# Routed tiles with the expert's gate and up weights as stationary operand, and an earlier order of the steps at the end of the layer

## The edit

Four things are done at once. (1) The routed gate and up weights get a place of their own (over buffers of the first attention), and are loaded once the first attention's last group has been through it. (2) ScalarE copies the tile's expert's weights, 128x512, to one of three fixed places, and these are the stationary operand of four products whose moving operand is the turned record tile, so that the activation comes out turned already; the turn of the activation on TensorE and its copy on ScalarE go. (3) The down product has two banks, gate and up three, and the ring of record tiles 15 places for 12. (4) The second last group's steps at the end of the main loop stand a beat or so earlier, its scatters partly later, the first table is in two parts ahead of the last normalisation's reciprocal, the last sequence's PV products stand ahead of the tiles, and the steps woven into the tiles stand one tile earlier.

```diff
-    RING = 12
+    RING = 15
@@
+        rt_gu = s1_work[:, 0:E * 2 * I]          # over xin, hkv, attn, hw, hb
-        rt_gu = qT[:].rearrange("p a k n -> p (a k n)")
@@
-        act4 = V[:, 0, 0:2 * I].rearrange("p (a b) -> p a b", a=2)
-        act4T = V[:, 0, 2 * I:4 * I].rearrange("p (a b) -> p a b", a=2)
+        act4 = V[:, 0, 0:3 * I].rearrange("p (a b) -> p a b", a=3)
+
+        w4 = [qT[:, 0].rearrange("p k n -> p (k n)")[:, 2 * I * r:2 * I * (r + 1)] for r in range(3)]
@@
-        MOVED = {(NG - 2, "normalise"): (L6 + 1, 0), (NG - 2, "turn h"): (L6 + 1, 1),
...
+        LATE = {(L6, 3): ("normalise",), (L6 + 1, 0): ("turn h", "copy h^T", "h^T low"),
+                (L6 + 1, 1): ("logits", "score", "route"),
+                (L6 + 1, 2): ("rank", "rows", "gate and up 0", "tanh 0", "activate 0"),
+                (L6 + 1, 3): ("gate and up 1", "tanh 1", "activate 1", "record"),
+                (L6 + 2, 0): ("down", "shared"), (L6 + 2, 2): ("scatter 0", "scatter 1"), (L6 + 3, 0): ("scatter 2", "scatter 3")}
@@
-        TABLE_STEPS = (8, 9, 11)
-        END_STEPS = range(9, 9 + E)
+        TABLE_STEPS = (7, 8, 10)
+        END_STEPS = range(8, 8 + E)
@@
-        gu_bank = [bank[2], r1.bank(("PV", B - 1, 0))]
-        at_bank = [r1.bank(("PV", B - 1, 1)), r1.bank(("out", B - 1))]
+        gu_bank = [bank[2], r1.bank(("PV", B - 1, 0)), r1.bank(("PV", B - 1, 1))]
+        down_bank = [bank[1], r1.bank(("out", B - 1))]
@@ sync
-            sp.wait_ge(s_ready, 4 * B)
+            sp.wait_ge(*r2.made((NG - 1, 10)))
+            sp.wait_ge(x1_in, NG)
...
+            sp.wait_ge(s_ready, 4 * (B - 2))     # ahead of the down weights alone
@@ vector, main loop
+                    if (n, b) == (B - 2, 0):
+                        dve.wait_ge(*r2.freed((NG - 2, "k")))
+                        first_table()
                     for g, step in steps_at(DVE_F, F_AT, n, b):
...
-                    if (n, b) == (B - 2, 3):
-                        dve.wait_ge(*r2.freed((NG - 2, "k")))
-                        first_table()
+                    if (n, b) == (B - 2, 2):
+                        fill_first_table()
@@ scalar, tiles
+            def copy_weights(j):
+                if j >= 3:
+
+                    act.wait_ge(gu_ready, j - 2)
+                if j == ROUND1:
+                    act.wait_ge(table, TABLE_2)
+                half, i = (0, j) if j < ROUND1 else (1, j - ROUND1)
+                e = act.value_load(exp_tab[0:1, half, i:i + 1], min_val=0, max_val=E - 1)
+                nc.scalar.copy(w4[j % 3], rt_gu[:, bass.ds(e * (2 * I), 2 * I)]).then_inc(w4_in, 1)
...
+                if j + 1 < TILES:
+                    copy_weights(j + 1)
...
-                if 0 <= j - 2 < TILES:
-                    act.wait_ge(at_ready, j - 1)
-                    if j >= 4:
-                        act.wait_ge(dn_ready, j - 3)
-                    nc.scalar.copy(act4T[:, j % 2], at_bank[j % 2][:, 0:I]).then_inc(at_copied, 1)
@@ tensor, tiles
+            prob_v(B - 1, 0)
+            prob_v(B - 1, 1)
             for j in range(TILES + 3):
+                if j == 1:
+                    out_product(B - 1)
...
-                    pe.matmul(gu_bank[(j - 1) % 2][:], recT[:, (j - 1) % 2], rt_gu[:, bass.ds(e * (2 * I), 2 * I)],
-                              start=True, stop=True).then_inc(gu_ready, 1)
+                    pe.wait_ge(w4_in, j)
+                    if j > 3:
+
+                        pe.wait_ge(act_done, j - 3)
+                    for c in range(2 * I // P):
+                        last = pe.matmul(gu_bank[(j - 1) % 3][:, c * P:(c + 1) * P], w4[(j - 1) % 3][:, c * P:(c + 1) * P],
+                                         recT[:, (j - 1) % 2], start=True, stop=True)
+                    last.then_inc(gu_ready, 1)
...
-                    for h in range(I // P):
-                        last = pe.transpose(at_bank[j % 2][:, h * P:(h + 1) * P],
-                                            act4[:, j % 2, h * P:(h + 1) * P], ident[:])
-                    last.then_inc(at_ready, 1)
...
-                        last = pe.matmul(bank[1][:, 0:D], act4T[:, (j - 3) % 2, h * P:(h + 1) * P],
+                        last = pe.matmul(down_bank[(j - 3) % 2][:, 0:D], act4[:, j % 3, h * P:(h + 1) * P],
                                          rt_dn[:, bass.ds(e * I + h * P, P)], start=(h == 0),
                                          stop=(h == I // P - 1))
```

More of the change, by code:

```diff
@@ L114, in decoder_layer @@
         xwo = sb("xwo", [P, NK, D])
-        xin = sb("xin", [P, 2, GB, D])
+        s1_work = sb("s1_work", [P, 2 * GB * D + GB * (3 * D + AH) + 3 * GB * D])
         ctx_nat = sb("ctx_nat", [P, GB, DE])
@@ L127, in decoder_layer @@
         qsT = sb("qsT", [P, GB * S])
-        hkv = sb("hkv", [P, GB, 3 * D + AH])
         kvm = sb("kvm", [P, GB, KVW])
         rden1 = sb("rden1", [P, GB, AH])
-        attn = sb("attn", [P, GB, D])
-        hw = sb("hw", [P, GB, D])
-        hb = sb("hb", [P, GB, D])
         x1 = sb("x1", [P, GB, D])
@@ L199, in decoder_layer @@
         exp_tab = sb("exp_tab", [1, 2, ROUND1], I32)
+        ends = list(itertools.accumulate([2 * GB * D, GB * (3 * D + AH), GB * D, GB * D, GB * D], initial=0))
+        xin, hkv, attn, hw, hb = [s1_work[:, a:b] for a, b in zip(ends, ends[1:])]
+        xin = xin.rearrange("p (a b n) -> p a b n", a=2, b=GB)
+        hkv, attn, hw, hb = [v.rearrange("p (b n) -> p b n", b=GB) for v in (hkv, attn, hw, hb)]
+        rt_gu = s1_work[:, 0:E * 2 * I]
         x1n = xn
@@ L285, in decoder_layer @@
         act_done = sem("activation_done")
-        at_ready = sem("activation_turned")
-        at_copied = sem("activation_turned_copied")
+        w4_in = sem("tile_weights_copied")
         dn_ready = sem("down_ready")
@@ L313, in decoder_layer @@
                    (3, 3): "residual"}
-        PE_F = {(1, 3): "turn h", (2, 0): "logits", (2, 1): "gate and up 0", (2, 2): "rank",
+        PE_F = {(1, 3): "turn h", (2, 0): "logits", (2, 2): "rank", (2, 1): "gate and up 0",
                 (5, 0): "gate and up 1", (5, 1): "down"}
         ACT_F = {(1, 3): "copy h^T", (2, 0): "score", (2, 1): "tanh 0", (5, 0): "tanh 1"}
-        DVE_F = {(1, 1): "normalise", (1, 3): "h^T low", (2, 0): "route", (2, 1): "activate 0", (2, 2): "rows",
+        DVE_F = {(1, 1): "normalise", (1, 3): "h^T low", (2, 0): "route", (2, 2): "rows", (2, 1): "activate 0",
                  (5, 0): "activate 1", (5, 1): "shared"}
@@ L323, in decoder_layer @@
         L6 = F_AT[-1]
-        MOVED = {(NG - 2, "normalise"): (L6 + 1, 0), (NG - 2, "turn h"): (L6 + 1, 1),
[L325 to L333, removed]
+        LATE = {(L6, 3): ("normalise",), (L6 + 1, 0): ("turn h", "copy h^T", "h^T low"),
[3 more added lines that the diff above has]
+                (L6 + 2, 0): ("down", "shared"), (L6 + 2, 2): ("scatter 0", "scatter 1"), (L6 + 3, 0): ("scatter 2", "scatter 3")}
+        MOVED = {(NG - 2, step): beat for beat, steps_ in LATE.items() for step in steps_}
+        MOVED.update({
                  (0, "turn context"): (-7, 2), (0, "context high"): (-7, 2), (0, "context low"): (-7, 2),
@@ L338, in decoder_layer @@
                  (1, "project first pair"): (-1, 0), (1, "first pair"): (-1, 0),
-                 (1, "project second pair"): (-1, 1), (1, "second pair"): (-1, 1)}
+                 (1, "project second pair"): (-1, 1), (1, "second pair"): (-1, 1)})
         def steps_at(table_, starts, n, b):
@@ L344, in steps_at @@
                     if MOVED.get((g, step), (a + slot, int(beat))) == (n, b)]
[L347 to L352, removed]
-        TABLE_STEPS = (8, 9, 11)
-        END_STEPS = range(9, 9 + E)
+        PE_TAIL = {3: ["turn h"], 4: ["logits"], 5: ["gate and up 0"], 6: ["rank"], 7: ["gate and up 1"],
+                   9: ["down"]}
+        ACT_TAIL = {3: ["copy h^T"], 5: ["score", "tanh 0"], 7: ["tanh 1"]}
+        DVE_TAIL = {2: ["normalise"], 3: ["h^T low"], 5: ["route", "activate 0"], 6: ["rows"], 7: ["activate 1"],
+                    9: ["shared"]}
+        POOL_TAIL = {1: ["rstd"], 6: ["record"], 9: ["scatter 0"], 10: ["scatter 1"], 11: ["scatter 2"],
+                     12: ["scatter 3"]}
+        TABLE_STEPS = (7, 8, 10)
+        END_STEPS = range(8, 8 + E)
         S1_BANKS = {"turn x": [(0, "dve")], "project first pair": [(1, "dve"), (2, "dve")],
@@ L901, in first_table, with fill_first_table @@
                 count_tiles(ROUND1, ALU.is_ge)
+            def fill_first_table():
                 entry(nc.vector.tensor_scalar(taken[:, 1:], tiles_to[:], float(ROUND1), None, ALU.min))
@@ L966, in _ @@
                         ffn(g, step)
-                    if (n, b) == (B - 2, 3):
-                        dve.wait_ge(*r2.freed((NG - 2, "k")))
-                        first_table()
+                    if (n, b) == (B - 2, 2):
+                        fill_first_table()
             def activate(j):
                 dve.wait_ge(gu_tanh, j + 1)
[L973 to L977, removed]
```

(52 more changed lines are left out.)

## The computation

```python
def _swiglu(x, wg, wu, wd):
    return jax.nn.silu(x @ wg) * (x @ wu) @ wd
logits = x @ gate_w                      # 4096 tokens, 8 experts
top_val = jnp.max(logits, axis=-1, keepdims=True)
top_id = jnp.argmax(logits, axis=-1)
xs = x * jax.nn.sigmoid(top_val)
g = jnp.einsum('th,ehi->eti', xs, rt_gate)   # h = 128, i = 256
u = jnp.einsum('th,ehi->eti', xs, rt_up)
act = jax.nn.silu(g) * u
y = jnp.einsum('eti,eih->eth', act, rt_down)
onehot = jax.nn.one_hot(top_id, E, dtype=x.dtype)
routed = jnp.einsum('eth,te->th', y, onehot)
shared = _swiglu(x, sh_gate, sh_up, sh_down)
x = x + (shared + routed)                # each part on a normalised x
```

## Baseline

| | |
|---|---|
| median of 3 | 635.06 us (633.57 to 636.18) |
| the profiled execution | 639.09 us, span 637.4 us |
| TensorE busy in the span | 598.8 us (94%) |
| VectorE, ScalarE, GpSimd busy | 428.6, 426.8, 311.0 us |
| granted TensorE clock, mean | 0.983 |

### Its profile

One profiled execution on the slowest core, in us unless ns is written; L12 is line 12 of the kernel. 1 busy time (PEld: TensorE's weight loads), 2 busy tenths in 40 slices (PEclk: granted clock), 3 DMA queues, 4 the chain that ended last, 5 costly groups with the idle time before them and its releaser, 6 DMA issues.

```text
span 637.4 us, 15087 instructions
## 1 busy us (share of the span) xinstructions
PE 598.8 (94%) x5291; PEld 518.0 (81%) x5291; DVE 428.6 (67%) x1183; ACT 426.8 (67%) x1514; POOL 311.0 (49%) x331
## 2 busy tenths in 40 slices
PE   7878999999999999999999999999999996998993
PEld 6766899889989998999899989998989875664661
DVE  3759666877776778677867786778665665584562
ACT  3558778787777777777777777777778764443551
POOL 3545552365436643664366436633643254245553
PEclk8899999999999999999999999999999998998997
DMA  6300000100010001000100000000000008333520
GB/s 168 93 19 13 17 2 1 31 2 2 1 31 18 18 2 30 19 19 1 30 19 18 1 14 19 18 2 1 19 18 1 2 34 260 96 86 124 146 73 9
DMA packets 24954, 23.50 MB, mean 37 GB/s; under 512 B 7007, under 2 KB 22497, under 8 KB 24880
## 3 DMA queue, kind: packets, MB, share of 16 engines
q1 hardware_dynamic: 20368, 14.91, 8.8%
q0 software_dynamic: 2784, 6.32, 2.7%
q10 hardware_dynamic: 1728, 1.32, 0.8%
HBM read 15.03 MB, written 7.95 MB: 36 GB/s over the span
## 4 chain that ended last, share of the span: by engine, by line
PE 78%; DVE 11%; ACT 4%; issue 3%; DMA 1%; POOL 1%; SPq 0%; DVEq 0%; POOLq 0%
PE bank L1154 11%; PE bank L1269 9%; PE bank L1301 9%; PE bank L1155 8%; PE bank L1156 8%; PE bank L1279 8%; PE bank L1290 7%; PE bank L1394 4%; PE bank L1419 2%; PE bank L1161 2%; PE bank L1250 2%; ACT prob L1046 2%; DVE stats L660 2%; DVE mneg L830 1%; DVE attn L716 1%
## 5 line engine op out<-in xcount | busy, mean ns | idle before, releaser
L1046 ACT ACTIVATE prob<-bank,mneg 128x128 f32<-128x128 f32 x512 | 182.4, 377 | 80.1 <-DVE mneg L830 80.0
L572 POOL TENSOR_TENSOR prob<-prob,rden 128x512 f32<-128x512 f32 x128 | 130.8, 1043 | 102.9 <-DVE rden L837 102.8
L1046 ACT ACTIVATION_READ_ACCUMULATOR prob<-bank,mneg 128x1 f32 x512 | 110.0, 215 | 0.0
L1052 ACT COPY probT<-bank 128x512 f32<-128x512 f32 x128 | 76.9, 601 | 29.9 <-PE bank L1279 29.8
L830 DVE TENSOR_REDUCE mneg<-bank 128x4 f32<-128x512 f32 x128 | 80.3, 669 | 18.4 <-PE bank L1269 18.3
L1279 PE MATMUL bank<-ident,prob 128*128 128x128 f32 x512 | 78.5, 276 | 5.4 <-POOL prob L572 4.6
L511 POOL TENSOR_TENSOR rstd<-var_eps,neg_half 128x4 f32<-128x4 f32 x24 | 24.7, 1031 | 117.5 <-DVE var_eps L665 117.5
L1269 PE MATMUL bank<-kT,qT 64*128 64x128 f32 x1024 | 74.4, 285 | 3.2 <-issue 1.8
L1269 PEld LDWEIGHTS bank<-kT,qT 64*128 64x128 f32 x1024 | 62.2, 187 | 14.3 <-issue 12.2
L1279 PEld LDWEIGHTS bank<-ident,prob 128*128 128x128 f32 x512 | 59.9, 142 | 10.7 <-issue 5.0
L1290 PE MATMUL bank<-probT,V 128*64 128x128 f32 x1024 | 64.3, 279 | 0.8 <-ACT probT L1052 0.8
(11 more groups left out here) (197 smaller groups left out, 1347.0 us busy)
## 6 DMA issues: line engine op xcount, KB each, us to landing
prob<-routed SPq DMA_DIRECT2D x39, 128.5 KB, 2.1
xin<-in_x_dram SPq DMA_DIRECT2D x8, 256.0 KB, 2.9
ctx_nat<-in_ctx_dram SPq DMA_DIRECT2D x8, 192.0 KB, 2.5
routed<-blank ACTq DMA_DIRECT2D x8, 128.5 KB
qT<-in_L_ffn_rt_gate_dram SPq DMA_DIRECT2D x1, 1024.0 KB
qT<-in_L_ffn_rt_up_dram SPq DMA_DIRECT2D x1, 1024.0 KB
out_dram<-probT,prob POOLq DMA_INDIRECT x39
prob<-in_L_xattn_Wq_dram SPq DMA_DIRECT2D x1, 512.0 KB, 5.8
```

Of the source, the lines that this page charges most:

```text
L572: nc.gpsimd.tensor_tensor(view, view, spread(rden[:, m % 2, c * NC:(c + 1) * NC], 2, S), ALU.mult)\
L1046: last = nc.scalar.activation(prob[:, m % 2, p * S:(p + 1) * S], score_bank(m, c)[:, i * S:(i + 1) * S], ACT.Exp, bias=mneg[:, m % 2, p:p ...
L1052: nc.scalar.copy(probT[:, m % 2, c * 512:(c + 1) * 512], made(r1, ("T", m, c))[:])\
```

## A guess before measuring

VectorE's first table was taken to bound the main loop's end, TensorE the routed phase. Gains of 5 + 6.5 + 2 = 13.5 us gave 621.5 us, between 612 and 631.

## Measured

The kernel now needs 1.0% less time.

The changed kernel takes 629.44 us (median of 6, 628.53 to 629.93), against 634.8 us for the kernel before (median of 6, 633.26 to 637.8). The ratio on record is 0.9897 with a 95% interval of 0.9871 to 0.9923; the two medians alone give 0.9916. So it is faster, by 5.4 us by the medians and 6.5 us by the ratio, and the forecast was 13.5. The profiled execution took 629.93 us, with a span of 628.2 us.

A forecast was written before the change was run, and what follows sets the result against it.

The forecast's parts named there:

- The step that failed: End of the main loop: taking the first tile table off VectorE's chain gains 5 of its 7.0 us.
- 0.25 us a tile over 26 tiles: Routed phase: tiles at TensorE's pace gain 0.25 us each over some 26 tiles, 6.5 us in all.
- 0.86 was estimated: Routed tiles: gate and up, as four narrower products in place of one, take an estimated 0.86 us, as before.
- where 2 were forecast: First 13 tiles, slowed by the last group's steps: another 2 us gained.
- The strongest way to the other side: Routed tiles: ScalarE's queue pushes a tile to 2.0 us, costing 10.5 us, about 640 us; slower by over 0.5%: 0.07.
- up to 1.5 had been allowed: Routed tiles: ScalarE takes at most 1.5 us a tile, before reading the expert's number.

## Afterwards

### Why the prediction was right in direction and wrong in size

The main cause of the measured outcome is that the tiles gained about what they should, up to 7.5 us, while the end of the main loop, from which 5 us were expected, gained nothing: the change issued the last scatters later, and the first record of the tiles came no sooner. Positions are told from one mark, GpSimd's last normalisation ahead of everything that the change moves (492.26 us in the kernel before, 492.65 in the changed one).

The kernel before was traced twice. From the first output to the last it takes 77.7 us in one trace, which has a wait of 2.4 us that the other has not, and 73.3 in the other; the changed kernel takes 65.8, and the runs with its tiles 65.8 to 67.4. The first output stands 58.9 and 59.3 us behind the mark before, and 60.75 after; but with the stores of blank rows issued by SyncE, which alters nothing ahead of this point, it stands at 59.34. So the start lost between nothing and 1.9 us. By the second trace of before and the changed kernel's own it is -7.5 + 1.4, and 0.4 us more behind the last output, so -5.7 us, against the 5.4 us between the medians. Single traces differ by 1.4 us at the start and by 4.4 us in the tiles, so that such a close agreement is in part luck.

**The step that failed.** "I count 5 of the 7.0 us as gained, since the next wait (softmax, scatter, first record) appears soon after." The 7.0 us were VectorE's first tile table, which held back the last reciprocal. The next wait came so soon that it took all of it. The table did leave the chain: the last normalisation of the softmax starts 39.3 us behind the mark instead of 43.9. But the same change moved two scatters of the second last group behind that normalisation in GpSimd's fixed order, and the first record can't be loaded until the last of them has landed. Its issue moved from 528.80 us (36.5 behind the mark) to 535.45 (42.8), and the first record's turn on TensorE came 48.6 us behind the mark after the change, for 48.1 before. One release was exchanged for another that comes at the same time.

**What the late record met.** In the kernel before, the last sequence's two PV products and its output product were spread among the first tiles. After the change the PV products stand ahead of them, and the output product still stands behind the first record's turn in TensorE's order, so at the hand-over there is nothing that TensorE may do: it is idle for 3.2 us, and its granted clock is then 0.50 from 543 to 548 us, where the output product takes 3.75 us for 2.02 at the full clock. Page "TensorE: Matmul & The Clock Gate" of the Trainium skill, Part 1, says that "the default state is throttled, and activity releases the throttle"; the trace agrees, 0.50 behind the idle stretch, 0.95 from 548 to 551 us and 1.00 behind that. The low clock is not new, though: the kernel before has it a little earlier, with PV products of 3.12 us in one trace and an output product of 3.30 us in the other. That the place of the PV products left the hole is read from the order of the steps; no run put them back alone.

**What shows it.** With the four scatters put ahead of the last normalisation and nothing else changed, the wait is gone, the output product has its full speed, and the kernel takes 625.77 us, 0.9820 of before: by the ratios 4.9 us better than the change as made, and 11 us better than the kernel before, which took 636.63 us beside it. With the old order of the end put back and the new tiles kept, it takes 629.35 us, 0.9868 of before, which can't be told from the change as made (0.9897): so the new order brought nothing. Against this run the order with all scatters early is worth about 3 us (0.9820 for 0.9868, intervals that just overlap), still not 5. With unused products keeping TensorE busy in the hole, the clock stays up and the first output comes 0.8 to 2.2 us earlier (58.55 us behind the mark, for 59.34 and 60.75 in two traces without them), but the kernel's ratio of 0.9875 is not clear of 0.9897. With the record early it comes another 3.3 us sooner, at 55.22. The late record is the larger part, the clock the smaller.

**The tiles.** The forecast counted 0.25 us a tile over 26 tiles, and that held. The pace went from 1.73 to 1.45 us, with gate and up at 0.89 us (0.86 was estimated) and the turn of the activation gone. Outputs 17 to 38 take 29.3 us, for 35.2 in the second trace of before: 5.9 us, where 6.5 were forecast. The 17 tiles ahead of them gained 1.7 us (36.5 for 38.1), where 2 were forecast. How much of this each part gave (the products turned round, the second down bank, the deeper buffers) is open, since no run took them apart.

**The strongest way to the other side** was ScalarE, with the number read and the weight copy in one queue, at 2.0 us a tile. In part it was there: in tiles 8 to 15, where ScalarE also issues the stores of blank rows, a tile takes about 1.9 us. But moving those stores to another queue gave nothing (631.1 us, 0.9912 of before). GpSimd, with outputs and scatters at 1.28 us each without a break, and the first record of the second table, for which TensorE then waited 1.58 us, hold the same stretch. In the steady tiles ScalarE keeps up with TensorE: it is busy for 14.79 of 20 us there, 1.07 us a tile, where up to 1.5 had been allowed.

**The range** of 612 to 631 us held the time; the 13.5 us did not, and they missed by the one term that was discounted by feel (5 of 7.0) instead of being followed to the next release.

### What to carry to other kernels

When an item is moved off the chain, write down for the next consumer every release that it waits for, with the time of each in the new order, and not only the one that was last: here the record waited for the table and for the scatters, and the change moved one of them earlier and the other later. In an engine's fixed order, moving one step ahead puts another step behind, and that one may feed a second path. When independent work is gathered ahead of a hand-over, look whether the gap that it used to fill is now empty.

### What the runs showed of the hardware

Some small VectorE instructions took several times as long beside a GpSimd instruction. The comparison that starts the table's count (1x256) took 3.00 us in the kernel before, at 529.12 us in its first trace and 531.42 in its second, while GpSimd was in a normalisation (in the first trace from 529.78 to about 531.83). In the changed kernel, beside the issue of a scatter and no arithmetic on GpSimd, it took 0.46 us. All three traces with the old order have 3.00 us there, all four with the new one 0.46 or 0.47. A conversion of 128x4 numbers took 1.73 us beside GpSimd's product for the record (513.37, VectorE's timeline of the changed kernel), for 0.17 us in the run with the old order. The first row is VectorE's in the second trace of the kernel before, the others are of the changed kernel:

```profile
531.42 3.00 DVE L872 TENSOR_TENSOR over<-cnt,steps 1x256 f32<-1x256 f32 x1
```

```profile
513.37 1.73 DVE L820 CAST row_i<-row_f 128x4 int32<-128x4 f32 x1
...
521.22 0.46 DVE L874 TENSOR_TENSOR over<-cnt,steps 1x256 f32<-1x256 f32 x1
```

So about 2.5 of the table's 7.0 us went on this one comparison beside GpSimd. Not every instruction is held: two reductions of 128x512 from a bank (L832) took 1.29 us together beside the normalisation at 519.05 of the changed kernel, and 0.67 us each is their mean over the layer. Page "SBUF — State Buffer" of the Trainium skill, in its section "Terms", has VectorE and GpSimd arbitrate for a shared port pair that one holds for a whole instruction while the other is blocked. These rows agree with it in that VectorE's instructions end within 0.3 us of GpSimd's (532.12 and 531.83; 515.10 and 515.06). They don't show why the two that were held had not ended by then: they started 0.6 to 0.7 us ahead of GpSimd's product by the trace, longer than they take elsewhere, and spans on GpSimd are rough.
